# One low part of 1,024 columns per expert in place of two of 512, output products four pieces behind, four buffers of inner values

## Chip, core and metric

The kernel runs on one core of one Trainium2 chip. The metric is the device time of one execution in microseconds. The kernel before takes 719.13 us (median of 3 runs, 717.12 to 720.18).

## The reference

A block of a vision transformer over 4 images of 56x56 tokens with 64 channels, all in fp32:

```
h = windowed attention(x)            # 4x4 windows, shifted, 8 heads, softmax
h = concat(cls token, h)             # 3137 tokens an image
h = h + linear attention(layernorm(h))
y = layernorm(h)
scores = y @ Wg.T + bg               # 8 experts, the best 2 by softmax
for e in range(8):
    hid = relu(y @ W1[e].T + b1[e])  # 64 -> 256
    out += combine[..., e] * (hid @ W2[e].T + b2[e])   # 256 -> 64
h = h + out
```

Every expert is computed for every token; the two-of-eight choice enters as a weight.

## The kernel before, in words

Five engines run instruction streams of their own, written by hand, which meet only at counters (semaphores). The order on each engine is the order of the program text. Three stages follow one another: windowed attention (28 steps, to about 240 us), the linear attention's sums (to about 337 us), and the experts (from there to the end). The change touches the last alone.

**Precision.** Products run in fp16 on pairs of values: a high part (the value rounded to fp16) and a low part (what rounding left). A product of two such pairs takes three passes of TensorE, high x high, high x low, low x high.

**Rounds.** The experts work through 24 rounds of 512 tokens and a tail of 4 x 65. A round has 16 pieces (`CH`), numbered c; piece c is half m = c % 2 (`NM` = 2) of expert e = c // 2. `expert_blocks` (L365) gives every engine the same frame: for each piece the engine's `chunk`, then those steps of preparation for the next rounds that a table (L356 to L358) hangs on that piece: on VectorE selection and weights behind pieces 1 and 2, normalising behind 3, the sum with the mixed tokens behind 6, statistics behind 7 and 8, epsilon behind 9, gate scores and comparison behind 13 to 15; on TensorE the mixing behind 5, the transposes behind 8, the gate behind 11; on ScalarE the high part of normalised tokens behind 5, the copies of the transposed tokens (`columns`) behind 9; on GpSimd a constant behind 4, the low part of normalised tokens behind 5, the power for the deviation behind 10.

**A piece.**
1. TensorE, `hidden` (L1040): two products of 512 columns into a PSUM bank. `z_src` names it: bank 2*(e % 2)+m, so four banks serve two experts. It waits until the low part of the piece four before is done (`h_lo`, L1043).
2. ScalarE, L613: relu, written as fp16 to `hh[e % 2]`.
3. VectorE, L855: relu of the same bank less `hh`, written to `hl[e % 2]`: the low part. It waits for L613 and counts `h_lo` up by 1.
4. TensorE, `output` (L1048), `LAG` = 3 pieces later (`behind`, L400): for four groups of 128 tokens three products of 64 columns each into bank 4 or 5, with a bias product ahead at m = 0. It waits for the low part of its piece.
5. With an expert's second half done, ScalarE copies the sums (`ye`, L621), and GpSimd multiplies them by the token's weight (`yc`, L487) and adds them up (`acc`, L493); SyncE stores `acc` after the eighth expert.

`o_l`, a tile of 128 x 12,544 fp16, holds low parts of the attention's output; its last readers are the projections of the second stage (L945).

Of the kernel before, what the change touches and what calls it, by code (L numbers as in the profile page):

```python
# [7 lines left out]
P = 128  # L8
F32 = mybir.dt.float32
F16 = mybir.dt.float16  # L10
ALU = mybir.AluOpType
ACT = mybir.ActivationFunctionType
# [14 lines left out]
T = 512  # L27
# [4 lines left out]
E, HID = 8, 256  # L32
NM = HID // P
G1 = B * NB
CH = E * NM
LAG = 3
EPS = 1e-5
SCALE = 1.0 / float(np.sqrt(np.float32(C / NH)))
MASKED = -1e30
# [4 lines left out]
def swin_linattn_moe(nc, x, first, tables, late, ident, cls, f1, fb1, f2, fb2, out):  # L44
    ctx = ExitStack()
    with ctx:
        def sb(name, shape, dt=F32):
            return ctx.enter_context(nc.sbuf_tensor(name, shape, dt))

        def sem(name):  # L50
            return ctx.enter_context(nc.semaphore(name))
# [49 lines left out]
        o_l = sb("o_l", [P, B * TOK], F16)  # L101
# [27 lines left out]
        gcnt, gmx, gex = sb("gcnt", [P, NT * E]), sb("gmx", [P, NT]), sb("gex", [P, NT, E])  # L129
        gsum, grec = sb("gsum", [P, NT]), sb("grec", [P, NT])  # L130
        comb = [sb(f"comb{i}", [P, NT, E]) for i in range(2)]
        hh = [sb(f"hh{i}", [P, NM, T], F16) for i in range(2)]
        hl = [sb(f"hl{i}", [P, NM, T], F16) for i in range(2)]
        ye = [sb(f"ye{i}", [P, NT, C]) for i in range(2)]
        yc = sb("yc", [P, NT, C])
        acc = [sb(f"acc{i}", [P, NT, C]) for i in range(2)]
# [9 lines left out]
        def bank(i, n=1):  # L146
            return ps[:, 512 * i:512 * (i + n)]
# [15 lines left out]
        def z_src(e, m, n):  # L163
            return bank(2 * (e % 2) + m)[:, 0:n]

        def y_src(e, w, nt):
            return ps_ye[e % 2][0:w, 0:nt * C].rearrange("p (t c) -> p t c", c=C)
# [31 lines left out]
        S = {n: sem(n) for n in names}  # L199
# [54 lines left out]
        def past(g, n):  # L254

            return not isinstance(g, int) or g >= n
# [108 lines left out]
        def expert_blocks(engine, prep, body):  # L365

            full, tail = (P, NT), (TW, B)  # L370

            def prepare(piece, r, u):
                if not isinstance(r, int) or r <= G1:
                    piece(r, u, *(tail if isinstance(r, int) and r == G1 else full))

            def one(r, u, shape):
                for c in range(CH):
                    body(c, r, u, *shape)
                    for at, piece in prep:
                        if at % CH == c:  # L380
                            n = 1 - at // CH
                            prepare(piece, r + n, (u + n) % 2)
            for at, piece in prep:
                if at < CH:
                    prepare(piece, 0, 0)
            for at, piece in prep:
                if at < 0:
                    prepare(piece, 1, 1)
            for u in range(2):
                one(u, u, full)  # L390
            with engine.Fori(1, G1 // 2 - 1) as i:
                for u in range(2):
                    one(i * 2 + u, u, full)
            one(G1 - 2, 0, full)
            one(G1 - 1, 1, full)
            one(G1, 0, tail)
            for c in range(CH, CH + LAG):
                body(c, G1, 0, *tail)

        def behind(c, r, u, w, nt):  # L400

            c -= LAG
            if c >= 0:
                return c // NM, c % NM, r, u, w, nt
            return (c // NM + E, c % NM, r - 1, 1 - u, P, NT) if past(r, 1) else None
# [98 lines left out]
        def _(act):  # L504
# [104 lines left out]
            def chunk(c, r, u, w, nt):  # L609
                e, m, n = c // NM, c % NM, w * nt  # L610
                if e < E:
                    act.wait_ge(S["z_done"], r * CH + (c + 1))
                    nc.scalar.activation(hh[e % 2][:, m, 0:n], z_src(e, m, n), ACT.Relu).then_inc(S["h_hi"], 1)  # L613
                done = behind(c, r, u, w, nt)
                if done and done[1] == NM - 1:
                    f, _, q, _, w, nt = done
                    k = q * E + f
                    act.wait_ge(S["e_done"], k + 1)
                    if past(q, 1) or f >= 2:
                        act.wait_ge(S["yc_ready"], k - 1)  # L620
                    nc.scalar.activation(ye[f % 2][0:w, 0:nt, :], y_src(f, w, nt), ACT.Copy).then_inc(S["ye_ready"], 1)  # L621
            expert_blocks(act, [(HIGH, high), (COLUMNS, columns), (GEXP, gate_exp)], chunk)


        @block.vector
        def _(dve):
# [223 lines left out]

            def chunk(c, r, u, w, nt):
                e, m, n = c // NM, c % NM, w * nt
                if e < E:
                    dve.wait_ge(S["h_hi"], r * CH + (c + 1))
                    nc.vector.scalar_tensor_tensor(hl[e % 2][:, m, 0:n], z_src(e, m, n), 0.0, hh[e % 2][:, m, 0:n],  # L855
                                                   ALU.max, ALU.subtract).then_inc(S["h_lo"], 1)
            expert_blocks(dve, [(MIXED, mixed), (STATS, stats), (MOMENTS, moments), (EPSILON, epsilon), (NORMAL, normal),
                                (GSCORES, gate_scores), (COMPARE, compare), (AHEAD, ahead), (COUNT, count), (SELECT, select),
                                (TOTAL, total), (WEIGH, weigh)], chunk)


        @block.tensor
        def _(pe):
# [184 lines left out]
            def output(f, m, r, u, w, nt):  # L1048
                k = r * E + f
                if m == 0:  # L1050
                    if past(r, 1) or f >= 2:
                        pe.wait_ge(S["ye_ready"], k - 1)
                    nc.tensor.matmul(ps_ye[f % 2][:, 0:nt * C], one_rows[:, :],
                                     fb2_sb[:, None, f * C:(f + 1) * C].broadcast_to([P, nt, C]), start=True,
                                     stop=False, skip_group_check=True)
                pe.wait_ge(S["h_lo"], k * NM + (m + 1))
                for t in range(nt):
                    dst = ps_ye[f % 2][:, t * C:(t + 1) * C]
                    hi = hh[f % 2][:, m, t * w:t * w + P]
                    lo = hl[f % 2][:, m, t * w:t * w + P]  # L1060
                    nc.tensor.matmul(dst, hi, f2_h[:, f * NM + m, :], start=False, stop=False, skip_group_check=True)  # L1061
                    nc.tensor.matmul(dst, hi, f2_l[:, f * NM + m, :], start=False, stop=False, skip_group_check=True)  # L1062
                    ins = nc.tensor.matmul(dst, lo, f2_h[:, f * NM + m, :], start=False, stop=m == NM - 1, skip_group_check=True)  # L1063
                if m == NM - 1:
                    ins.then_inc(S["e_done"], 1)

            def chunk(c, r, u, w, nt):
                if c == 0:
                    pe.wait_ge(S["xb_ready"], r + 1)
                if c < CH:  # L1070
                    hidden(c, r, u, w * nt)
                ready = behind(c, r, u, w, nt)
                if ready:
                    output(*ready)
# [84 lines left out]
```

## Time and profile before

| | us |
|---|---|
| median of 3 runs | 719.13 |
| the profiled execution | 721.62 |
| its span | 719.8 |
| PE busy in the span | 630.3 (88%) |
| DVE busy | 599.5 (83%) |
| ACT busy | 504.3 (70%) |
| POOL busy | 513.5 (71%) |

PE is TensorE (PEld its weight loads), DVE VectorE, ACT ScalarE, POOL GpSimd. The shares are averages over three stages with different limits. The experts fill the right half of the span, so a reader looks at one round of them: which engine has no idle time there, and what the others wait for. Matmuls overlap in the records, so TensorE's busy time is not time at its peak; the start of one to the start of the next is the better measure. The same holds for VectorE and ScalarE, whose instructions overlap their successors slightly.

### The profile page before, as it was taken

Reading aid. Unit: us, or ns where it says so; the run is one execution under the profiler, and the core shown is the slowest. Engines: PE = TensorE matmul, PEld = TensorE weight load, DVE = VectorE, ACT = ScalarE, POOL = GpSimd, SP = SyncE. Lnnn points to the kernel's source line nnn. Section 1 sums busy time; section 2 is a strip of 40 time slices with the busy share of each in tenths; the row PEclk is TensorE's granted clock in tenths of the full one; section 3 lists DMA queues with packets and bytes.
Section 4 is the critical chain, followed back from the end, with each engine's and each line's share of the span. In section 5 each row is a group of like instructions: output and inputs, shape, how many; then the busy total and the mean of one; then the engine's idle time right before and its main releaser. Section 6 shows DMA issues by size and latency. Waiting matters only on the chain.

```text
span 719.8 us, 40430 instructions
## 1 busy us (share of the span) xinstructions
PE 630.3 (88%) x16428; PEld 483.3 (67%) x16428; DVE 599.5 (83%) x1787; ACT 504.3 (70%) x1132; POOL 513.5 (71%) x694
## 2 busy tenths in 40 slices
PE   3698999999999757756999999999999999999995
PEld 2587887888788756644666666666666666666665
DVE  3564677877978399955999999999999999999993
ACT  3665588878976244432788887888878888878884
POOL 5454467757664166632888888888888888888887
PEclk9999967757666555555999999999999999999998
DMA  6122212111200000000000000000000000000000
GB/s 177 30 68 68 68 38 69 40 45 39 63 20 15 4 1 1 0 1 1 10 10 10 8 7 13 9 7 7 7 7 15 7 7 7 7 15 7 9 10 13
DMA packets 22366, 16.97 MB, mean 24 GB/s; under 512 B 14377, under 2 KB 20010, under 8 KB 22314
## 3 DMA queue, kind: packets, MB, share of 16 engines
q1 hardware_dynamic: 22314, 16.27, 8.6%
q8 instruction: 33, 0.54, 0.3%
q14 instruction: 19, 0.16, 0.1%
HBM read 9.84 MB, written 3.21 MB: 18 GB/s over the span
## 4 chain that ended last, share of the span: by engine, by line
PE 34%; POOL 25%; issue 16%; DVE 14%; ACT 7%; POOLq 1%; DMA 1%; SPq 0%; ACTq 0%; DVEq 0%
POOL yc L487 12%; POOL acc L493 10%; PE ps L909 9%; PE ps L922 9%; DVE ln_n L325 4%; PE ps L893 4%; DVE hl L855 2%; POOL xt L335 2%; DVE smax L301 2%; PE ps L874 2%; ACT hh L613 2%; DVE h L735 1%; ACT ye L621 1%; ACT xa L602 1%; PE ps L876 1%
## 5 line engine op out<-in xcount | busy, mean ns | idle before, releaser
L855 DVE SCALAR_TENSOR_TENSOR hl<-ps,hh 128x512 f16<-128x512 f32 (+1 forms) x400 | 258.8, 666 | 6.1 <-ACT hh L613 2.7
L613 ACT ACTIVATE hh<-ps 128x512 f16<-128x512 f32 (+1 forms) x400 | 232.9, 587 | 37.7 <-PE ps L1046 37.2
L1061 PEld LDWEIGHTS ps<-f_h,hh 128*128 128x128 f16 x1600 | 147.4, 98 | 75.7 <-DVE hl L855 38.3
L1061 PE MATMUL ps<-f_h,hh 128*128 128x64 f16 x1600 | 181.9, 193 | 17.5 <-DVE hl L855 17.5
L1063 PE MATMUL ps<-f_h,hl 128*128 128x64 f16 x1600 | 182.0, 193 | 0.0
L1062 PE MATMUL ps<-f_l,hh 128*128 128x64 f16 x1600 | 182.0, 193 | 0.0
L1062 PEld LDWEIGHTS ps<-f_l,hh 128*128 128x128 f16 x1600 | 143.9, 98 | 19.9
L1045 PE MATMUL ps<-xa,w_h 128*128 128x512 f16 (+1 forms) x400 | 151.2, 378 | 0.0
L487 POOL TENSOR_TENSOR yc<-ye,comb 128x256 f32<-128x256 f32 (+1 forms) x200 | 130.5, 652 | 29.0 <-ACT ye L621 11.2
L1046 PE MATMUL ps<-xb,w_l 128*128 128x512 f16 (+1 forms) x400 | 150.9, 377 | 0.0
L1063 PEld LDWEIGHTS ps<-f_h,hl 128*128 128x128 f16 x1600 | 144.2, 98 | 0.0
L493 POOL TENSOR_TENSOR acc<-acc,yc 128x256 f32<-128x256 f32 (+1 forms) x175 | 128.7, 736 | 13.7
L319 POOL TENSOR_TENSOR ln_r<-ln_v,half_neg 128x4 f32<-128x4 f32 (+1 forms) x50 | 50.8, 1016 | 40.3 <-DVE ln_v L315 40.3
L621 ACT ACTIVATE ye<-ps 128x256 f32<-128x256 f32 (+1 forms) x200 | 75.7, 378 | 2.9 <-POOL yc L487 2.1
L529 ACT ACTIVATE spread_buf<-q_s,first_consts 128x448 f16<-128x448 f16 x112 | 65.7, 657 | 15.9 <-DVE q_s L681 15.9
L922 PE MATMUL ps<-px,spread_buf 64*64 64x32 f16 x3136 | 71.8, 195 | 2.7 <-issue 2.7
L909 PEld LDWEIGHTS ps<-k_h,spread_buf 64*64 64x64 f16 x1568 | 67.6, 131 | 9.3 <-issue 9.2
L922 PEld LDWEIGHTS ps<-px,spread_buf 64*64 64x64 f16 x3136 | 68.6, 130 | 3.4 <-issue 2.9
L909 PE MATMUL ps<-k_h,spread_buf 64*64 64x16 f16 x1568 | 70.1, 186 | 0.0
L909 PE MATMUL ps<-k_l,spread_buf 64*64 64x16 f16 x1568 | 69.3, 185 | 0.0
L909 PEld LDWEIGHTS ps<-k_l,spread_buf 64*64 64x64 f16 x1568 | 67.9, 131 | 0.0
L652 DVE SCALAR_TENSOR_TENSOR sc<-ps,score_tables 128x448 f32<-128x448 f32 x28 | 17.5, 625 | 59.5 <-PE ps L909 59.5
(148 smaller groups left out, 1402.2 us busy)
## 6 DMA issues: line engine op xcount, KB each, us to landing
xf<-in_x SPq DMA_DIRECT2D x24, 224.0 KB, 3.7
xv<-xs SPq DMA_DIRECT2D x28, 112.0 KB, 2.0
out_dram<-acc SPq DMA_DIRECT2D x24, 128.0 KB, 2.0
stage<-in_f SPq DMA_DIRECT2D x12, 128.0 KB, 3.2
xf<-in_x SPq DMA_DIRECT2D x8, 112.0 KB, 2.7
stage<-in_fb SPq DMA_DIRECT2D x4, 128.0 KB, 3.3
late_consts<-in_late SPq DMA_DIRECT2D x1, 357.0 KB
score_tables<-in_tables SPq DMA_DIRECT2D x1, 344.0 KB, 5.4
```

What stands on the lines that cost most here:

```text
L487: nc.gpsimd.tensor_tensor(yc[0:w, 0:nt, :], ye[e % 2][0:w, 0:nt, :], comb[u][0:w, 0:nt, e:e + 1].broadcast_to([w, nt, C]), ALU.mult).then_ ...
L493: nc.gpsimd.tensor_tensor(acc[u][0:w, 0:nt, :], first, yc[0:w, 0:nt, :], ALU.add).then_inc(S["acc_ready"], 1)
L613: nc.scalar.activation(hh[e % 2][:, m, 0:n], z_src(e, m, n), ACT.Relu).then_inc(S["h_hi"], 1)
L621: nc.scalar.activation(ye[f % 2][0:w, 0:nt, :], y_src(f, w, nt), ACT.Copy).then_inc(S["ye_ready"], 1)
L855: nc.vector.scalar_tensor_tensor(hl[e % 2][:, m, 0:n], z_src(e, m, n), 0.0, hh[e % 2][:, m, 0:n], ALU.max, ALU.subtract).then_inc(S["h_lo" ...
L909: ins = nc.tensor.matmul(ps_s[u % 2][rows, cols], q, k[rows, cols], start=k is k_h, stop=k is k_l)
L922: ins = nc.tensor.matmul(ps_o[u % 2][rows, n * 2 * WIN:(n + 1) * 2 * WIN], v_block(u % 2, rows, n, a), probs, start=k == 0, stop=k == 3)
L1045: nc.tensor.matmul(z_src(e, m, n), w1_h[:, cols], xa[u][:, 0:n], start=True, stop=False)
L1046: nc.tensor.matmul(z_src(e, m, n), w1_l[:, cols], xb[u][:, 0:n], start=False, stop=True).then_inc(S["z_done"], 1)
L1061: nc.tensor.matmul(dst, hi, f2_h[:, f * NM + m, :], start=False, stop=False, skip_group_check=True)
L1062: nc.tensor.matmul(dst, hi, f2_l[:, f * NM + m, :], start=False, stop=False, skip_group_check=True)
L1063: ins = nc.tensor.matmul(dst, lo, f2_h[:, f * NM + m, :], start=False, stop=m == NM - 1, skip_group_check=True)
```

## The change

VectorE makes the low part of an expert in one instruction, over both banks (1,024 columns), behind the expert's second piece, and counts `h_lo` up by 2. Inner values have four buffers of each kind, taken from `o_l` (elements of 1,024 columns, eight in all). The output products and what follows them run four pieces behind the hidden products in place of three. The waits of TensorE keep their text.

```
-LAG = 3
+LAG = 4
...
-        hh = [sb(f"hh{i}", [P, NM, T], F16) for i in range(2)]
-        hl = [sb(f"hl{i}", [P, NM, T], F16) for i in range(2)]
+        hh, hl = ([o_l[:, i * NM * T:(i + 1) * NM * T].rearrange("p (m n) -> p m n", m=NM) for i in range(first, first + 4)]
+                  for first in (0, 4))
...
-                    nc.scalar.activation(hh[e % 2][:, m, 0:n], z_src(e, m, n), ACT.Relu).then_inc(S["h_hi"], 1)
+                    nc.scalar.activation(hh[e % 4][:, m, 0:n], z_src(e, m, n), ACT.Relu).then_inc(S["h_hi"], 1)
...
-                if e < E:
+                if e < E and m == NM - 1:
                     dve.wait_ge(S["h_hi"], r * CH + (c + 1))
-                    nc.vector.scalar_tensor_tensor(hl[e % 2][:, m, 0:n], z_src(e, m, n), 0.0, hh[e % 2][:, m, 0:n],
-                                                   ALU.max, ALU.subtract).then_inc(S["h_lo"], 1)
+                    z = bank(2 * (e % 2), NM).rearrange("p (m n) -> p m n", m=NM)[:, :, 0:n]
+                    nc.vector.scalar_tensor_tensor(hl[e % 4][:, :, 0:n], z, 0.0, hh[e % 4][:, :, 0:n],
+                                                   ALU.max, ALU.subtract).then_inc(S["h_lo"], NM)
...
-                    hi = hh[f % 2][:, m, t * w:t * w + P]
-                    lo = hl[f % 2][:, m, t * w:t * w + P]
+                    hi = hh[f % 4][:, m, t * w:t * w + P]
+                    lo = hl[f % 4][:, m, t * w:t * w + P]
```

## Rows read from the trace of the kernel before

**Rows 1.** Busy time by engine in one round (windows); (x) counts instructions, PEclk granted clock.
```profile
core 0: us, PE busy (x) PEld busy (x) DVE busy (x) ACT busy (x) POOL busy (x), PEclk, DMA share, GB/s
515.17:530.27 15.10, 14.39 (x254) 10.13 (x253) 14.76 (x42) 12.27 (x29) 13.34 (x20) 1.00 0.04 9
```

**Rows 2.** Low parts: costliest groups of the page; then source line L855, min/median/max.
```profile
L855 DVE SCALAR_TENSOR_TENSOR hl<-ps,hh 128x512 f16<-128x512 f32 (+1 forms) x400 | 258.8, 666 | 6.1 <-ACT hh L613 2.7
...
L855 DVE SCALAR_TENSOR_TENSOR hl<-ps,hh x400: 410/675/693, 338.8 to 710.6; 128x512 f16<-128x512 f32 x128, 128x260 f16<-128x260 f32 x6
```

**Rows 3.** Timeline of VectorE: start us, duration us, line, operation; idle before in brackets.
```profile
514.86 2.80 DVE L855 SCALAR_TENSOR_TENSOR hl<-ps,hh 128x512 f16<-128x512 f32 x4
517.57 0.18 DVE L805 TENSOR_TENSOR gs<-ps,late_consts 128x32 f32<-128x32 f32 x1
...
521.62 0.17 DVE L835 SCALAR_TENSOR_TENSOR gex<-gcnt,gex 128x32 f32<-128x32 f32 x1
...
523.12 0.68 DVE L855 SCALAR_TENSOR_TENSOR hl<-ps,hh 128x512 f16<-128x512 f32 x1
523.72 1.28 DVE L325 TENSOR_SCALAR ln_n<-h,ln_m,ln_r 128x64 f32<-128x64 f32 x4
524.92 1.87 DVE L855 SCALAR_TENSOR_TENSOR hl<-ps,hh 128x512 f16<-128x512 f32 x3
526.72 0.41 DVE L785 TENSOR_TENSOR h<-ps,res 128x256 f32<-128x256 f32 x1
...
529.62 0.32 DVE L315 TENSOR_SCALAR ln_v<-ln_m 128x4 f32<-128x4 f32 x1
529.95 2.04 DVE L855 SCALAR_TENSOR_TENSOR hl<-ps,hh 128x512 f16<-128x512 f32 x3
...
702.03 0.75 DVE L855 SCALAR_TENSOR_TENSOR hl<-ps,hh 128x260 f16<-128x260 f32 x2
```

**Rows 4.** Timeline of TensorE's weight loads, one wait.
```profile
523.85 0.10 PEld L1061 LDWEIGHTS ps<-f_h,hh 128*128 128x128 f16 x1 [0.24 <-DVE hl L855]
```

**Rows 5.** Timeline of GpSimd, same round.
```profile
515.17 0.62 POOL L487 TENSOR_TENSOR yc<-ye,comb 128x256 f32<-128x256 f32 x1 [0.35 <-ACT ye L621]
...
522.53 0.62 POOL L487 TENSOR_TENSOR yc<-ye,comb 128x256 f32<-128x256 f32 x1
...
524.10 0.63 POOL L487 TENSOR_TENSOR yc<-ye,comb 128x256 f32<-128x256 f32 x1
524.93 0.72 POOL L493 TENSOR_TENSOR acc<-h,yc 128x256 f32<-128x256 f32 x1 [0.21 <-POOL yc L487]
...
530.27 0.62 POOL L487 TENSOR_TENSOR yc<-ye,comb 128x256 f32<-128x256 f32 x1 [0.35 <-ACT ye L621]
```

**Rows 6.** Timeline of TensorE's products, same round.
```profile
527.01 0.40 PE L1028 MATMUL ps<-id_h,xt 128*128 128x128 f16 x4
527.25 0.38 PE L1045 MATMUL ps<-xa,w_h 128*128 128x512 f16 x1
527.46 0.38 PE L1046 MATMUL ps<-xb,w_l 128*128 128x512 f16 x1
...
528.14 0.38 PE L1045 MATMUL ps<-xa,w_h 128*128 128x512 f16 x1
...
528.92 0.38 PE L1045 MATMUL ps<-xa,w_h 128*128 128x512 f16 x1
...
530.02 0.38 PE L1045 MATMUL ps<-xa,w_h 128*128 128x512 f16 x1
```

**Rows 7.** Timeline of ScalarE, same round.
```profile
527.88 0.60 ACT L613 ACTIVATE hh<-ps 128x512 f16<-128x512 f32 x1 [0.36 <-PE ps L1046]
528.37 0.59 ACT L602 ACTIVATE xa<-ps 128x512 f16<-128x512 f16 x1
528.85 0.58 ACT L603 ACTIVATE xb<-ps 64x512 f16<-64x512 f16 x1
529.33 0.59 ACT L613 ACTIVATE hh<-ps 128x512 f16<-128x512 f32 x1
529.81 0.38 ACT L621 ACTIVATE ye<-ps 128x256 f32<-128x256 f32 x1
530.07 1.17 ACT L613 ACTIVATE hh<-ps 128x512 f16<-128x512 f32 x2
```

## The prediction

> **What bounds the kernel now.** I read the busy time of one round first, then the page's costliest groups, then the timelines of VectorE, TensorE, ScalarE and GpSimd over that round, and the waits beside their rows.
>
> In one round (512 tokens, 16 pieces) of 15.10 us VectorE is busy for 14.76, TensorE 14.39, GpSimd 13.34, ScalarE 12.27 [rows 1]. A low part of 128x512 lasts 675 ns, and its engine sat idle before 400 of them for 6.1 us together [rows 2], so VectorE is the bound. Three in a row take 1.87 us, so they start (1.87-0.675)/2 = 0.60 us apart [rows 3]: a duration of 0.675 overlaps its successor by 0.075. TensorE waits for low parts (0.24 us at 523.85 [rows 4]). GpSimd is close behind: its waits in the round are 0.35 and 0.21 us [rows 5], so by itself it would need about 14.54.
>
> The round's length is from GpSimd, where the row that ends a wait for ScalarE stands at 515.17 and again at 530.27 [rows 5]. The first low part of the first round starts at 338.8 and the first of the tail at 702.03 [rows 2, 3]: 363.2 us, 24 rounds of 15.13. Whatever a round gains or loses comes 24 times.
>
> **What the change removes and adds.**
>
> *VectorE.* Per expert, two low parts (2 x 0.60 = 1.20 us of the engine's order) become one of 1,024 columns. No row shows it. The row's shapes, 410 ns at the shortest (260 columns) and 675 (512), give 1.05 ns a column, so 1,024 columns last 0.675+0.54 = 1.21 us and start the next thing after 1.21-0.075 = 1.13 [rows 2, 3]. Bounds: 1.07 (512 columns' worth more without any fixed part of its own) and 1.35 (two instructions' durations, if reading across two banks cost something). I take 1.21/1.13, which is on the line of the two shapes. Gain: 0.07 us an expert, 8 x 0.07 = 0.56 us a round, 13 us over 24 rounds, if VectorE stayed the bound. The work between low parts is unchanged, but it now stands only behind odd pieces. Start to start, less 0.60 for each low part between [rows 3]: behind low part 0 (selection and weights) 521.62 to 523.12, 1.50-0.60 = 0.90; behind 1 (normalising) 523.72 to 524.92, 1.20; behind 2 and 3 together, 526.72 to 529.62, 2.90-3x0.60 = 1.10; behind 4, 529.62 to 529.95, 0.33; behind 5 nothing; behind 6 and 7 together, 517.57 to 521.62, 4.05-4x0.60 = 1.65. Sum 5.18. VectorE alone: before 9.60+5.18 = 14.78 (the observed 15.10 has 0.3 of waits), after 8x1.13+5.18 = 14.22.
>
> *The wait that grows.* The hidden products of expert f+2 overwrite the two banks of expert f, and wait for its low parts. Before, each piece freed its own bank: from a low part over the product four pieces on to its low part are 0.15+0.21+0.42+0.60+0.02+0.675 = 2.08 us, against the 3.78 that four pieces last, so 1.7 us of slack hid it. Now both banks come free only at the end of one long instruction, and that instruction can start only when ScalarE has done the second piece. The ring from the end of low part f to the end of low part f+2: TensorE's next product 0.15 (weights 0.05 after the low part at 523.12+0.68, plus a load of 0.10 [rows 3, 4]); hidden product, bias and output products 0.89 (527.25 to 528.14 [rows 6]); first half of the second hidden product 0.21 (527.25 to 527.46); from its second half to ScalarE 0.42 (527.46 to 527.88 [rows 6, 7]); ScalarE 0.60; to VectorE 0.02 (529.33+0.60 to 529.95 [rows 3, 7]); the low part 1.21. Sum 3.50 us for two experts. Queued behind this wait on TensorE are all output products, and behind VectorE's wait its gating and layer-norm work.
>
> Per pair of experts VectorE itself needs: 0 to 2, 2.03+2.33 = 4.36; 2 to 4, 2x1.13+1.10 = 3.36; 4 to 6, 2x1.13+0.33 = 2.59; 6 to 8, 2.26+1.65 = 3.91. The ring replaces the smaller numbers:
> - 2 to 4: the transposes of the next round stand between pieces 8 and 9 on TensorE, 0.24 us (527.01 to 527.25 [rows 6]), inside the ring: 3.74.
> - 4 to 6: TensorE starts hidden piece 12 not at 0.15 behind low part 4 but at 0.20: from low part 2 it needs 0.15 + two pairs of pieces at 1.67 (527.25 to 528.92) + 0.24 + 0.21 of gate products (528.92 to 530.02 less 0.89) [rows 6] = 3.94 against 3.74. So 3.55. ScalarE's copies of the next tokens stand here too: from the start of piece 9's relu 0.48+0.26 (output copy, which now comes ahead of them) +0.48+0.48 to piece 10, then 0.48+0.60+0.02+1.21 [rows 7] = 4.01 to the end of low part 5; the relu started 1.83 before low part 4's end, so this is 2.2 behind it; low part 6 is then due at 3.35, no more than the ring.
> - 0 to 2 and 6 to 8 stay VectorE's; the ring from 7 over the round's end adds 0.02.
>
> Round: 4.36+3.74+3.55+3.91+0.02 = 15.58, against 15.10. VectorE's 0.56 is gained, then about 1.3 us of waiting for ScalarE is added in the two quiet pairs.
>
> By the Trainium skill, VectorE: DVE Perf Modes (The TRN2 errata), an instruction from PSUM takes 120 cycles beside its columns and one large tile pays a fixed cost once: 0.125 us an expert, an estimate of 24 us over the kernel, where the rows' spacing gives 13. It speaks for the rival below that is faster. By the Trainium skill, Perfetto Trace Analysis (Matmuls), product groups should rotate through banks so that emptying one overlaps the next group; this trace does that bank by bank, and a pair of banks freed together rotates at half the grain, in line with the ring.
>
> *Output products one piece later.* They wait for the same low part as the hidden product just ahead of them, so TensorE's 0.24 and longer waits there go, and what is late next is the hidden product: no gain of its own. On ScalarE the output copy moves from even to odd pieces, counted above. On GpSimd expert 0 of a round is combined behind piece 5 instead of 4, and the low part of the normalised tokens behind it. By the order of its work (1.57 us an expert, 522.53 to 524.10 [rows 5]) it then ends about 0 to 0.2 us after TensorE is ready to transpose; I take 0.07 a round, on the ring: 15.65.
>
> *Four buffers of inner values.* They lie in an attention tile whose last readers run before the experts; they add no instruction and no transfer, and nothing waited for the two buffers but through the banks. Cost nothing; bounds +-0.05 us a round. Stores (128 KB each) are asynchronous and unchanged.
>
> *Ends.* One more piece runs after the last: GpSimd closes the kernel, its first combination of the tail comes up to one piece (0.8) later but it is behind by then; I take +0.5, between 0 and 1.
>
> Sum: 24 x (15.65-15.10) = 13.2, +0.5 = 13.7 on the profiled execution's 721.62 (span 719.8): 735.3. That execution is 2.5 above the median of 719.13, so **733**.
>
> **Rivals.**
> - *VectorE's saving arrives (faster).* The ring is shorter than summed, because TensorE runs ahead or latencies overlap. For it: VectorE is 98% busy, and its own need falls to 14.22. Against: in pair 4 to 6 it has 0.33 of other work to hide a ring of 3.5. GpSimd's 14.54 is the next floor: 24 x -0.56 = -13.4, so 706; if half arrives, 712. Chance 0.19.
> - *They cancel (same).* Ring 3.36 in both quiet pairs (transposes overlapped): 4.36+3.36+3.4+3.91 = 15.03 to 15.2, 717 to 722. Chance 0.14.
> - *Slower still.* The long instruction costs 1.35, or GpSimd's late tokens hold the transposes by 0.2 to 0.4 in the ring; each 0.1 stands twice in the two ring-bound pairs: 15.9 to 16.2, 738 to 746. Chance 0.15.
> - *The change does not do what it says:* the count of low parts would stay 400; the wait on piece c+1 at odd c alone excludes it.
>
> **How the numbers follow.** Forecast case (15.4 to 15.8 a round, 727 to 737) 0.52, slower still 0.15, same 0.14, faster 0.19. A measurement here tells 0.5% (3.6 us) from no change. Slower 0.67, same 0.14, faster 0.19. The likeliest case's own range is 727 to 737; for 8 in 10 it reaches to 711 and 743, leaving out the full saving and the worst pile-up.
>
> **What would show it.** Low parts: 200, 1.21 us each for 1,024 columns (1.35 and the bank crossing costs). VectorE idle of about 1.3 us a round, put down to ScalarE's relu, at low parts 4, 5 and 6 (pieces 9 to 13); if those waits are absent, the ring is wrong. TensorE's waits for low parts at the hidden product (L1045) where there were none, none at the first output product. Rounds of 15.65; under 15.0 and the forecast is wrong, with GpSimd then without waits. Busy time of TensorE and GpSimd as before. TensorE's clock stays at its full level, as in this round [rows 1]; a lower one would make the comparison another.

## The result, and the profile after

The changed kernel takes 756.33 us (median of 4 runs, 753.09 to 756.66) against 719.08 for the kernel before beside it: a ratio of 1.0511, 95% interval [1.0474, 1.0548]. It is 37 us slower; 733 was predicted, with a range that ended at 743.

The profiled execution has a span of 751.3 us. Its two stages ahead of the experts happened to be shorter (the first low part starts at 333.5, not at 338.8), with the same code. From the first low part to the end are 417.8 us, before 719.8-338.8 = 381.0: the experts cost 36.8 more, and that is all of it. In the table further on this length is given for each kernel.

The page's costliest groups of the kernel after, to be read against [rows 2] (here `o_l` stands for `hh` and `hl`, whose buffers lie in it):

```profile
L613 ACT ACTIVATE o_l<-ps 128x512 f16<-128x512 f32 (+1 forms) x400 | 230.0, 589 | 71.3 <-PE ps L1047 66.4
L856 DVE SCALAR_TENSOR_TENSOR o_l<-ps,o_l 128x1024 f16<-128x1024 f32 (+1 forms) x200 | 239.6, 1198 | 22.9 <-ACT o_l L613 21.4
L1046 PE MATMUL ps<-xa,w_h 128*128 128x512 f16 (+1 forms) x400 | 152.0, 380 | 48.6 <-DVE o_l L856 48.5
...
L487 POOL TENSOR_TENSOR yc<-ye,comb 128x256 f32<-128x256 f32 (+1 forms) x200 | 126.4, 632 | 62.1 <-ACT ye L621 51.6
```

The low parts are 200, and the engine waits 22.9 us before them in place of 6.1. TensorE waits 48.5 us for them at the hidden product (L1046), where no wait stood before. ScalarE waits for TensorE, and GpSimd 51.6 us for ScalarE's output copy: the engine that had hardly a gap now has many.

One round of the kernel after by engine (windows), from the low part of expert 0 to the next one; it answers to [rows 1]:

```profile
515.86:532.50 16.64, 14.66 (x253) 10.42 (x252) 15.68 (x35) 12.49 (x28) 13.36 (x20) 1.00 0.04 8
```

A round lasts 16.64 us for 15.10, 1.54 more, and 24 x 1.54 = 37. TensorE's clock is at its full level as before. VectorE is busy for 15.68 us of it, 0.92 *more* than in a round before, though it makes eight low parts fewer (35 instructions in the stretch for 42). The timeline of VectorE in that round, against [rows 3] (start, duration, line; idle before it in brackets):

```profile
515.86 1.21 DVE L856 SCALAR_TENSOR_TENSOR o_l<-ps,o_l 128x1024 f16<-128x1024 f32 x1
516.99 0.38 DVE L835 SCALAR_TENSOR_TENSOR gex<-gcnt,gex 128x32 f32<-128x32 f32 x1
...
518.01 1.22 DVE L856 SCALAR_TENSOR_TENSOR o_l<-ps,o_l 128x1024 f16<-128x1024 f32 x1
519.15 0.48 DVE L325 TENSOR_SCALAR ln_n<-h,ln_m,ln_r 128x64 f32<-128x64 f32 x1
519.55 0.76 DVE L325 TENSOR_SCALAR ln_n<-h,ln_m,ln_r 128x64 f32<-128x64 f32 x1
520.23 0.66 DVE L325 TENSOR_SCALAR ln_n<-h,ln_m,ln_r 128x64 f32<-128x64 f32 x1
520.80 0.30 DVE L325 TENSOR_SCALAR ln_n<-h,ln_m,ln_r 128x64 f32<-128x64 f32 x1
521.03 1.21 DVE L856 SCALAR_TENSOR_TENSOR o_l<-ps,o_l 128x1024 f16<-128x1024 f32 x1
522.16 0.41 DVE L785 TENSOR_TENSOR h<-ps,res 128x256 f32<-128x256 f32 x1
522.63 1.23 DVE L856 SCALAR_TENSOR_TENSOR o_l<-ps,o_l 128x1024 f16<-128x1024 f32 x1
...
524.75 1.23 DVE L856 SCALAR_TENSOR_TENSOR o_l<-ps,o_l 128x1024 f16<-128x1024 f32 x1
525.89 0.56 DVE L315 TENSOR_SCALAR ln_v<-ln_m 128x4 f32<-128x4 f32 x1
526.95 1.22 DVE L856 SCALAR_TENSOR_TENSOR o_l<-ps,o_l 128x1024 f16<-128x1024 f32 x1 [0.49 <-ACT o_l L613]
528.37 1.23 DVE L856 SCALAR_TENSOR_TENSOR o_l<-ps,o_l 128x1024 f16<-128x1024 f32 x1 [0.20 <-ACT o_l L613]
...
530.28 0.51 DVE L819 TENSOR_TENSOR gex<-gs,gmx 128x32 f32<-128x32 f32 x1
...
531.04 1.21 DVE L856 SCALAR_TENSOR_TENSOR o_l<-ps,o_l 128x1024 f16<-128x1024 f32 x1
532.17 0.41 DVE L827 TENSOR_REDUCE gcnt<-gcmp 128x32 f32<-128x256 f32 x1
532.50 1.21 DVE L856 SCALAR_TENSOR_TENSOR o_l<-ps,o_l 128x1024 f16<-128x1024 f32 x1
```

The low parts, expert 0 to expert 0, start 2.15, 3.02, 1.60, 2.12, 2.20, 1.42, 2.67 and 1.46 us apart. By pairs, measured beside predicted: 0 to 2, 5.17 beside 4.36; 2 to 4, 3.72 beside 3.74 (3.81 with the 0.07 for GpSimd's lateness); 4 to 6, 3.62 beside 3.55; 6 to 8, 4.13 beside 3.91. So the two pairs that the ring of waits binds came out as summed, and the two that are VectorE's own work did not. The largest piece is normalising: 519.15 to 521.03 is 1.88 us, where 1.20 was taken from [rows 3].

GpSimd in the same stretch:

```profile
518.85 0.73 POOL L493 TENSOR_TENSOR acc<-acc,yc 128x256 f32<-128x256 f32 x1
519.53 0.72 POOL L469 TENSOR_TENSOR res<-res,cvec  x1
520.22 0.62 POOL L487 TENSOR_TENSOR yc<-ye,comb 128x256 f32<-128x256 f32 x1
521.04 0.72 POOL L493 TENSOR_TENSOR acc<-h,yc 128x256 f32<-128x256 f32 x1 [0.20 <-POOL yc L487]
```

The first three normalising instructions end at 519.63, 520.31 and 520.89; GpSimd's end at 519.58, 520.25 and 520.84. The fourth, in GpSimd's gap of 0.20, lasts 0.30. In the round before, the four taken singly:

```profile
523.72 0.30 DVE L325 TENSOR_SCALAR ln_n<-h,ln_m,ln_r 128x64 f32<-128x64 f32 x1
523.94 0.30 DVE L325 TENSOR_SCALAR ln_n<-h,ln_m,ln_r 128x64 f32<-128x64 f32 x1
524.16 0.61 DVE L325 TENSOR_SCALAR ln_n<-h,ln_m,ln_r 128x64 f32<-128x64 f32 x1
```

There one of them is held, to 524.77, 0.04 after GpSimd's instruction of 524.10 [rows 5]; the two ahead of it run free, since GpSimd had a gap ahead of that instruction. After the change the constant (`res`, L469) and the multiplication for expert 0 follow GpSimd's addition with no gap, and three are held. Over the stretch from 345 to 690 us the same instruction takes 546 ns in the mean for 381 before, so this round is no exception. By the Trainium skill, SBUF — State Buffer (Who interferes with whom), a two-port VectorE instruction and a GpSimd one exclude each other for a whole instruction, and whoever issues first holds the other up; the ends above agree with it, 0.04 to 0.06 us apart. The low part itself, which reads one operand from PSUM, keeps 1.22 us beside GpSimd's instructions: the median of the 200 is 1.224 and the longest 1.226.

### The profile page after: what moved, and what is told of

Same layout as the page of the kernel before. It is cut to its first block, busy times and chain, and to the rows that moved or that the text cites. A ratio compares the mean times of both kernels' runs of the same rounds, so it can differ in the third digit from the quotient of the medians.

```text
span 751.3 us, 40280 instructions
## 1 busy us (share of the span) xinstructions
PE 631.2 (84%) x16428; PEld 484.9 (65%) x16428; DVE 618.7 (82%) x1587; ACT 510.1 (68%) x1132; POOL 512.8 (68%) x694
## 4 chain that ended last, share of the span: by engine, by line
PE 44%; DVE 26%; issue 18%; ACT 7%; POOL 2%; DMA 1%; DVEq 1%; ACTq 0%; SPq 0%; POOLq 0%
PE ps L923 9%; DVE o_l L856 8%; PE ps L910 8%; DVE ln_n L325 6%; PE ps L1046 5%; PE ps L1047 4%; ACT o_l L613 4%; PE ps L894 3%; DVE smax L301 2%; PE ps L875 2%; PE ps L1062 2%; PE ps L1064 2%; PE ps L1063 2%; DVE h L735 1%; ACT xb L603 1%
## 5 line engine op out<-in xcount | busy, mean ns | idle before, releaser
L613 ACT ACTIVATE o_l<-ps 128x512 f16<-128x512 f32 (+1 forms) x400 | 230.0, 589 | 71.3 <-PE ps L1047 66.4
L856 DVE SCALAR_TENSOR_TENSOR o_l<-ps,o_l 128x1024 f16<-128x1024 f32 (+1 forms) x200 | 239.6, 1198 | 22.9 <-ACT o_l L613 21.4
L1046 PE MATMUL ps<-xa,w_h 128*128 128x512 f16 (+1 forms) x400 | 152.0, 380 | 48.6 <-DVE o_l L856 48.5
L1064 PE MATMUL ps<-f_h,o_l 128*128 128x64 f16 x1600 | 182.0, 193 | 0.0
L1063 PE MATMUL ps<-f_l,o_l 128*128 128x64 f16 x1600 | 182.0, 193 | 0.0
L1062 PE MATMUL ps<-f_h,o_l 128*128 128x64 f16 x1600 | 181.7, 193 | 0.0
L1062 PEld LDWEIGHTS ps<-f_h,o_l 128*128 128x128 f16 x1600 | 148.2, 98 | 45.4 <-DVE o_l L856 0.2
L487 POOL TENSOR_TENSOR yc<-ye,comb 128x256 f32<-128x256 f32 (+1 forms) x200 | 126.4, 632 | 62.1 <-ACT ye L621 51.6
L1063 PEld LDWEIGHTS ps<-f_l,o_l 128*128 128x128 f16 x1600 | 143.8, 98 | 24.8
L1064 PEld LDWEIGHTS ps<-f_h,o_l 128*128 128x128 f16 x1600 | 144.2, 98 | 0.0
L493 POOL TENSOR_TENSOR acc<-acc,yc 128x256 f32<-128x256 f32 (+1 forms) x175 | 132.2, 755 | 13.7
L1046 PEld LDWEIGHTS ps<-xa,w_h 128*128 128x128 f16 x400 | 39.1, 98 | 58.9 <-DVE o_l L856 57.6
L325 DVE TENSOR_SCALAR ln_n<-h,ln_m,ln_r 128x64 f32<-128x64 f32 (+1 forms) x200 | 72.0, 420 | 2.4 <-POOL ln_r L319 2.4
L910 PEld LDWEIGHTS ps<-k_h,spread_buf 64*64 64x64 f16 x1568 | 63.0, 125 | 9.2 <-issue 9.2
L910 PE MATMUL ps<-k_h,spread_buf 64*64 64x16 f16 x1568 | 65.6, 182 | 0.1
```

The costliest lines, as they stand in the source:

```text
L325: ins = nc.vector.tensor_scalar(ln_n[u][0:w, t, :], src[:, t, :], ln_m[u][0:w, t, 0:1], ln_r[u][0:w, t:t + 1], ALU.subtract, ALU.mult)
L487: nc.gpsimd.tensor_tensor(yc[0:w, 0:nt, :], ye[e % 2][0:w, 0:nt, :], comb[u][0:w, 0:nt, e:e + 1].broadcast_to([w, nt, C]), ALU.mult).then_ ...
L493: nc.gpsimd.tensor_tensor(acc[u][0:w, 0:nt, :], first, yc[0:w, 0:nt, :], ALU.add).then_inc(S["acc_ready"], 1)
L613: nc.scalar.activation(hh[e % 4][:, m, 0:n], z_src(e, m, n), ACT.Relu).then_inc(S["h_hi"], 1)
L856: nc.vector.scalar_tensor_tensor(hl[e % 4][:, :, 0:n], z, 0.0, hh[e % 4][:, :, 0:n], ALU.max, ALU.subtract).then_inc(S["h_lo"], NM)
L910: ins = nc.tensor.matmul(ps_s[u % 2][rows, cols], q, k[rows, cols], start=k is k_h, stop=k is k_l)
```

## The experiments

The experts' stage is the span less the start of the first low part, from one profiled execution each. Its length is the better number here: the stages ahead of it, with the same code, lasted from 333.5 to 345.3 us in these executions. TensorE's granted clock was 1.00 from 345 to 690 us in every one of them.

| kernel | median us | ratio to before | experts' stage us |
|---|---|---|---|
| before | 719 to 720 | 1 | 381.0 |
| after | 756.3 | 1.051 [1.047, 1.055] | 417.8 |
| lag4_two | 731.1 | 1.014 [1.008, 1.021] | 389.4 |
| two_at_odd | 747.0 | 1.039 [1.034, 1.044] | 403.7 |
| const_later | 759.0 | 1.054 [1.051, 1.056] | 421.9 |
| lag3_one | 775.6 | 1.080 [1.073, 1.087] | 434.9 |
| before_small | 698.5 | 0.968 [0.962, 0.974] | 358.1 |
| after_small | 723.3 | 1.005 [1.001, 1.008] | 383.4 |
| lag4_two_small | 692.1 | 0.958 [0.952, 0.965] | 352.4 |
| quiet_small | 720.9 | 1.002 [1.000, 1.005] | 382.0 |
| busy_small | 710.4 | 0.985 [0.980, 0.990] | 368.8 |
| odd_small | 708.8 | 0.984 [0.978, 0.990] | 369.6 |
| norm_act | 721.5 | 1.003 [0.999, 1.006] | 380.5 |
| eps_act | 721.9 | 1.003 [1.000, 1.005] | 380.9 |
| const_cut | 712.9 | 0.990 [0.984, 0.996] | 375.6 |
| const_cut_eps | 716.5 | 0.997 [0.993, 1.000] | 376.2 |
| after_const_cut | 752.0 | 1.047 [1.042, 1.052] | 409.7 |
| cand | 746.7 | 1.040 [1.033, 1.047] | 407.8 |

### The parts of the change

**lag4_two**: the change with the low parts as before.

```
-                if e < E and m == NM - 1:
+                if e < E:
...
+                    nc.vector.scalar_tensor_tensor(hl[e % 4][:, m, 0:n], z_src(e, m, n), 0.0, hh[e % 4][:, m, 0:n],
+                                                   ALU.max, ALU.subtract).then_inc(S["h_lo"], 1)
```

> The changed kernel's four buffers and distance of four pieces, but with VectorE's two low parts of 512 columns, each behind its own piece. Theory A (two causes: the two banks of an expert come free together after one long instruction, 0.5 us a round; and VectorE's normalising instructions run beside a closed row of GpSimd instructions and last 0.6 longer, 0.9 us a round with the smaller ones): the ring is gone, so 719 if the second cause goes with it, up to 735 if GpSimd's new order alone brings it. Rival B (the distance of four pieces or the buffers' place cost the time): 750 or more. A's mark in the trace: the four normalising instructions sum to 1.3 us (gone) or 1.9 (stays).

731.1: distance and buffers together cost 11 of the 37 us by the medians, 8 by the stage. Its timeline of VectorE:

```profile
515.72 1.77 DVE L325 TENSOR_SCALAR ln_n<-h,ln_m,ln_r 128x64 f32<-128x64 f32 x4
...
524.97 0.89 DVE L813 TENSOR_TENSOR gcmp<-gs 128x256 f32<-128x256 f32 x1
...
531.14 1.77 DVE L325 TENSOR_SCALAR ln_n<-h,ln_m,ln_r 128x64 f32<-128x64 f32 x4
```

A round is 531.14-515.72 = 15.42. VectorE has no wait at all before low parts here; normalising lasts 1.77 for 1.28 and the comparison 0.89 for 0.66 (0.42 where nothing stands beside it). My reading is that the later distance moves GpSimd's order against VectorE's and that this is the whole cost; lag4_two_small below bears it out, where the cost is gone with GpSimd's load. Rival B falls.

**two_at_odd**: two low parts of 512, both behind the second piece.

```
+                    for j in range(NM):
+                        nc.vector.scalar_tensor_tensor(hl[e % 4][:, j, 0:n], z_src(e, j, n), 0.0, hh[e % 4][:, j, 0:n],
+                                                       ALU.max, ALU.subtract).then_inc(S["h_lo"], 1)
```

> The changed kernel, but the low part of an expert is two instructions of 512 columns, one after the other, both behind the second piece, each freeing its own bank. VectorE's order is as coarse as in the changed kernel and 0.07 us an expert longer. Theory A: the first bank comes free 0.5 us earlier, the ring falls from 3.50 to 2.97 us, the quiet pairs lose their waits; round 14.8 to 15.3 plus whatever the contention adds (0 to 0.9): 720 to 742. Rival C (not the banks but VectorE's coarse order behind odd pieces costs the time, with output products and gating late): as the changed kernel or slower, 756 to 762.

747.0, 9 us less than with one of 1,024 and the stage 14 us shorter, though VectorE's work is 0.07 us an expert longer. Releasing the first bank earlier is worth more than the merge saves. It is 5 above theory A's range and 9 below rival C's, so this run does not decide between them: the coarse order behind odd pieces must cost something too (odd_small below). Normalising lasted 1.88 in one round here, so the contention stayed as well.

**lag3_one**: `LAG = 3`, one low part.

> The changed kernel with the output products three pieces behind, as before the change, and the one low part of 1,024 columns. Theory A: the first output product of an expert (0.46 us) now waits for the long low part ahead of the hidden product that waits for the same, so the ring grows from 3.50 to 3.85 us in the two quiet pairs, +17 us, less up to 15 where GpSimd's order is again that of the kernel before: 750 to 773. Rival B (the distance of four is what costs): 719 to 735.

775.6, just over theory A's 773, and far from rival B. With the longer low part the distance of four is needed: the stage is 17 us longer with three, as the ring's 0.35 in two pairs said. The up to 15 us that GpSimd's old order was to give back did not come: normalising lasts 1.76 here too, so it is not the distance alone that brings it.

**const_later**: `CONST = -11` for -12.

> The changed kernel with one step moved: GpSimd adds the constant to the residual rows behind piece 5, after its combination of expert 0, instead of behind piece 4. This opens a gap of one semaphore between its instructions while VectorE normalises, as the kernel before had. Theory A: the four normalising instructions fall from 1.96 to 1.3 us and they stand on the path: 24 x 0.6 = 14 us less, 742; the ring's part stays. Rival D (the slow normalising is a result of the bank wait's timing and not of that order): 756, no change.

759.0: a miss. Normalising fell only to 1.68, and two new costs came, as the timeline of VectorE shows:

```profile
521.66 0.77 DVE L813 TENSOR_TENSOR gcmp<-gs 128x256 f32<-128x256 f32 x1
...
527.86 1.68 DVE L325 TENSOR_SCALAR ln_n<-h,ln_m,ln_r 128x64 f32<-128x64 f32 x4
...
531.20 0.42 DVE L785 TENSOR_TENSOR h<-ps,res 128x256 f32<-128x256 f32 x1 [0.54 <-POOL res L469]
```

The comparison rose from 0.42 to 0.77, and the sum with the mixed tokens waits 0.54 for the constant. GpSimd has an instruction nearly everywhere in the round, so moving one moves the contention and does not remove it. Rival D is not borne out either: the durations did change with GpSimd's order.

### Without GpSimd beside VectorE

The three `_small` kernels cut GpSimd's two combining instructions to 4 of 64 channels and leave the others out:

```
-                                        comb[u][0:w, 0:nt, e:e + 1].broadcast_to([w, nt, C]), ALU.mult).then_inc(S["yc_ready"], 1)
+                                        comb[u][0:w, 0:nt, e:e + 1].broadcast_to([w, nt, 4]), ALU.mult).then_inc(S["yc_ready"], 1)
```

> The kernel before with GpSimd's two combining instructions (multiply by the weight, add up) over 4 of 64 channels instead of all; the other channels are left out. GpSimd is then idle most of a round and can hardly stand beside VectorE's instructions. Theory A: VectorE's order alone, with its instructions at their shortest (comparison 0.42 for 0.66, weights 0.19 for 0.36, epsilon 0.19 for 0.32): 0.5 us a round less, and some 6 us less at the end, where GpSimd's instructions close the kernel: 702, between 696 and 710. It is the measure for the next two.

> The changed kernel with the same cut of GpSimd's combining to 4 of 64 channels. Theory A: the contention goes (normalising 1.28 us, not 1.96), the ring stays: round 15.58 as the prediction's sum without GpSimd, 1.07 less than the changed kernel's 16.65: 756-26-6 = 724, that is 22 above the kernel before with the same cut. Rival D (contention is a consequence, the waits for the banks are all of the cause): 745 or more. Rival E (contention is all of the cause): 700, level with the kernel before with the same cut or below it by the saved 13.

> Two low parts of 512 columns, distance four, four buffers, and the same cut of GpSimd's combining. Theory A: without GpSimd beside it nothing is left of the 11 us that the distance of four cost: level with the kernel before with the same cut, within 4 us, or below it by up to 7 (VectorE's waits of 0.3 us a round gone). If it stays 10 above, the distance costs by itself.

698.5, 723.3 and 692.1, against 702, 724 and within 4 or up to 7 below: all three as theory A said. Rivals D and E fall. A round, as the mean of 24, is 14.35 us in the kernel before with the cut and 15.37 in the changed one. One round of the latter:

```profile
515.39 1.23 DVE L857 SCALAR_TENSOR_TENSOR o_l<-ps,o_l 128x1024 f16<-128x1024 f32 x1
...
517.58 1.22 DVE L857 SCALAR_TENSOR_TENSOR o_l<-ps,o_l 128x1024 f16<-128x1024 f32 x1 [0.89 <-ACT o_l L614]
519.00 1.23 DVE L857 SCALAR_TENSOR_TENSOR o_l<-ps,o_l 128x1024 f16<-128x1024 f32 x1 [0.20 <-ACT o_l L614]
...
526.02 1.12 DVE L325 TENSOR_SCALAR ln_n<-h,ln_m,ln_r 128x64 f32<-128x64 f32 x4
...
530.78 1.23 DVE L857 SCALAR_TENSOR_TENSOR o_l<-ps,o_l 128x1024 f16<-128x1024 f32 x1
```

It lasts 15.39; normalising at 526.02 takes 1.12, and the waits for the relu, 0.89 and 0.20 us, stand at low parts 5 and 6, two of the three where the prediction put them. Its low parts of experts 4, 6, 0, 2 and again 4 start at 515.39, 519.00, 522.82, 527.06 and 530.78: 3.61, 3.82, 4.24 and 3.72 apart, beside the prediction's 3.55, 3.91, 4.36 and 3.74. With the cut the change costs 24.8 us (25.3 in the stage); with GpSimd's full work 37. So some 25 us come with the change even then, and 12 only with GpSimd's full work. The 25 are more than the 13.7 of the prediction's sum, though the changed round is near its 15.58: the prediction took the round before as 15.10, and with GpSimd's load off that one is shorter as well.

Of 1.28 us a round between 15.39 and the 14.11 of two parts (lag4_two_small), the merges give back 8 x 0.07 = 0.56, and the waits for the relu take 1.09, less 0.14 that were there. Another piece was not foreseen. VectorE's small instructions depend on each other, and each waits about 0.1 us for the one before it unless a low part stands between them. With two parts it does. Rows of both, two parts first:

```profile
515.96 0.19 DVE L836 SCALAR_TENSOR_TENSOR gex<-gcnt,gex 128x32 f32<-128x32 f32 x1
...
516.66 0.18 DVE L841 TENSOR_REDUCE gsum<-gex 128x4 f32<-128x32 f32 x1
...
517.30 0.69 DVE L856 SCALAR_TENSOR_TENSOR o_l<-ps,o_l 128x512 f16<-128x512 f32 x1
```

```profile
523.95 0.18 DVE L836 SCALAR_TENSOR_TENSOR gex<-gcnt,gex 128x32 f32<-128x32 f32 x1
524.17 0.19 DVE L841 TENSOR_REDUCE gsum<-gex 128x4 f32<-128x32 f32 x1
...
524.88 1.22 DVE L857 SCALAR_TENSOR_TENSOR o_l<-ps,o_l 128x1024 f16<-128x1024 f32 x1
```

From 515.96 to 517.30, less one low part of 0.60, is 0.74 us; from 523.95 to 524.88 is 0.93. The statistics (0.80, then 0.98) and the gate's comparison (1.10, then 1.22) go the same way: 0.49 us a round in all. The remaining 0.4 I put down to small waits at the other low parts; that is not shown.

### Where in the round the merge costs

Both kernels merge four of the eight experts, the others keep two parts, on the base of lag4_two_small (stage 352.4):

```
+                if e < E and e in (3, 4, 5, 6):      # quiet_small; (0, 1, 2, 7) in busy_small
+                    if m == NM - 1:
...
+                elif e < E:
```

> Distance four, four buffers, GpSimd's combining cut to 4 of 64 channels (the other channels are left out); one low part of 1,024 columns only for experts 3, 4, 5 and 6, behind which VectorE has least other work, two of 512 for the others. Measure: all in two parts 692, all in one 723. Theory A (a ring of 3.50 us binds where VectorE's own need for two experts is below it, that is here): nearly all of the 31 us and the 6 that the other merges save: 715 to 726. Rival F (the cost is spread evenly over the merges): half, 707.

> As the run above, but one low part for experts 7, 0, 1 and 2, behind which VectorE has 0.9 us and more to do, two for the others. Theory A: the ring is covered there, the merges save 4 x 0.067 us a round: 6 less than 692, 684 to 692. Rival F: half of the 31, 707.

> Two low parts of 512 one after the other behind the second piece, each freeing its bank, with the same cut of GpSimd's combining. Against 723 for the one of 1,024 it tells how much of the cost is the late release of the first bank. Theory A: the ring falls from 3.50 to 2.97, VectorE's own need rises by 0.07 an expert; some of the two quiet pairs' waits remain: 700 to 714. If it stays at 723 or above, the cost is the coarse order behind odd pieces alone.

quiet_small's stage is 29.6 us longer than with no merge; merging all costs 31.0. As expected, merging there alone brings nearly the whole cost. busy_small is a miss: 16.4 longer, where 6 shorter was expected, and its median of 710.4 is near rival F's 707. The two halves sum to 46.0 and not to 31.0: the costs do not add, and merging where VectorE is busy is not free either. Its timeline of VectorE:

```profile
517.27 0.69 DVE L862 SCALAR_TENSOR_TENSOR o_l<-ps,o_l 128x512 f16<-128x512 f32 x1 [0.57 <-ACT o_l L614]
...
526.69 1.21 DVE L858 SCALAR_TENSOR_TENSOR o_l<-ps,o_l 128x1024 f16<-128x1024 f32 x1
```

The wait of 0.57 us for the relu is at piece 10, of an expert that is *not* merged. TensorE's piece 8 waits for the merged low part 2 (526.69 to 527.90), the transposes and ScalarE's copies of the next tokens come behind it, and piece 10's relu last. In the pair 2 to 4 the ring with the transposes in it (3.74) is above what VectorE needs, as the prediction's own sum has it; the classing of expert 2 as covered was wrong. With no merge a wait of 0.14 us stands there, so this is 0.43 of the 0.65 by which the mean round is longer; the rest is not divided. odd_small, 708.8, is within 700 to 714. Its stage is 17.2 us longer than with no merge: that is the coarse order behind odd pieces, with two instructions. One instruction in their place adds 13.8: what the late release of the first bank costs, less what the merge saves (13 by the spacing).

### What bounded the kernel before

Two kernels from the one before move work from VectorE to ScalarE. norm_act:

```
+                for t in range(nt):
+                    ins = nc.scalar.activation(ln_n[u][0:w, t, :], h2[u][0:w, t, :], ACT.Identity,
+                                               bias=ln_b[u][0:w, t:t + 1], scale=ln_r[u][0:w, t:t + 1])
+                ins.then_inc(S["lnorm"], 1)
```

> The kernel before, but the four normalising instructions of the experts' stage run on ScalarE (scale and bias a token); VectorE only makes the bias, 4 columns, 0.2 us. Theory A: VectorE is the bound and loses 1.2-0.2 = 1.0 us a round; GpSimd's own order, 14.5 us a round, is next: 24 x 0.5 = 12 us less, 708, between 703 and 716. If ScalarE's four instructions (about 1 us ahead of the relu of piece 6) are late for the low parts, 719 or more.

eps_act moves `ln_v = variance + EPS` to ScalarE:

> The kernel before, with one small instruction of the experts' layer norm (variance plus epsilon, 4 columns, 0.33 us of VectorE's order a round) made on ScalarE behind piece 10. Theory A: VectorE is the bound of a round and nothing else is added to a ring that binds: 24 x 0.3 = 7 us less, 709 to 715; GpSimd, 14.5 us a round, is not reached. If GpSimd's order or contention takes it back, 719.

721.5 and 721.9, both at the kernel before: two misses of the same kind. VectorE's timeline, norm_act first, then eps_act:

```profile
525.51 0.69 DVE L864 SCALAR_TENSOR_TENSOR hl<-ps,hh 128x512 f16<-128x512 f32 x1 [1.24 <-ACT hh L620]
```

```profile
529.02 0.69 DVE L861 SCALAR_TENSOR_TENSOR hl<-ps,hh 128x512 f16<-128x512 f32 x1 [0.25 <-ACT hh L621]
529.95 0.69 DVE L861 SCALAR_TENSOR_TENSOR hl<-ps,hh 128x512 f16<-128x512 f32 x1 [0.23 <-ACT hh L621]
```

And ScalarE's timeline of eps_act:

```profile
529.13 0.30 ACT L610 ACTIVATE ln_v<-ln_m,eps_t 128x4 f32<-128x4 f32 x1
529.32 1.07 ACT L621 ACTIVATE hh<-ps 128x512 f16<-128x512 f32 x2
```

What was taken away came back as waits for the relu: 1.24 us in one piece where ScalarE now normalises ahead of it; 0.25 at piece 10, whose relu stands behind the copies of the next tokens; and 0.23 at piece 11, whose relu now stands behind the moved epsilon, which takes 0.19 (529.13 to 529.32). Epsilon on VectorE had filled the first gap; the second is in the main a price of the move. So neither kernel shows what less work for VectorE alone would bring. Then GpSimd, whose constant is added to 4 of 64 channels in the next two, the others left out:

> The kernel before with GpSimd's constant added to 4 of 64 channels (the other channels are left out), 0.55 us of its order a round. Theory G (a round of the kernel before closes through GpSimd: eleven us of its own order to the low part of the tokens, then transposes, relu, copies and the output copy back to it, 4 us; VectorE alone was not the bound): 0.3 to 0.5 us a round less, 708 to 713. Theory H (VectorE alone is the bound): 719, but for a little contention.

> The same cut, and the epsilon instruction on ScalarE, which by itself gained nothing (721.9). Theory G: both loops are shorter, so now VectorE's 0.3 counts too: 700 to 708, below the kernel with the cut alone. Theory H: 712, as that instruction alone should have brought.

const_cut's stage is 5.4 us shorter, 712.9 as theory G had it. That does not yet make rival H fall, for the held epsilon is freed with it: its median falls from 323 to 153 ns, and in const_cut's timeline of VectorE the next low part starts 0.10 us behind it, in [rows 3] 0.33.

```profile
524.90 0.15 DVE L315 TENSOR_SCALAR ln_v<-ln_m 128x4 f32<-128x4 f32 x1
525.00 2.79 DVE L855 SCALAR_TENSOR_TENSOR hl<-ps,hh 128x512 f16<-128x512 f32 x4
```

24 x 0.23 = 5.5 us is the whole gain, so VectorE as the bound with a little contention explains const_cut as well. What speaks for GpSimd's loop are the waits. TensorE's transposes wait for GpSimd's low part of the tokens by 0.2 us a round in the kernel before and in eps_act, by 1.0 in norm_act, and not at all in const_cut; and GpSimd's own waits are the same in the first three. On top of const_cut epsilon's move brings nothing (376.2 for 375.6), where theory G wanted 5 us more; VectorE's new wait of 0.24 there is at piece 11, behind the moved instruction. My reading, argued from these waits and not shown by a run of its own, is that two loops of nearly one length closed a round of the kernel before: GpSimd's eleven us up to the tokens' low part, then transposes, relu, copies and output copy back to it; and VectorE's own order. const_cut shortened both.

**after_const_cut**: the constant cut in the changed kernel.

> The changed kernel with the same cut of the constant. GpSimd is not the bound there; the constant stands beside VectorE's normalising and holds one of its four instructions for 0.4 us, which are on the path. Contention by whole instructions: normalising falls from 1.96 to about 1.5, 756-10 = 746. If the next GpSimd instruction takes its place at once, 752 or more.

752.0; the stage is 8.1 us shorter. The timeline of VectorE has the normalising at

```profile
519.73 1.56 DVE L325 TENSOR_SCALAR ln_n<-h,ln_m,ln_r 128x64 f32<-128x64 f32 x4
```

1.56 us for 1.96, the expected 0.4 from one GpSimd instruction, and a round is 0.34 shorter in the mean: 24 x 0.34 = 8. The medians differ by only 4 us: 752.0 is what was expected for the case that the next GpSimd instruction takes the place of the one cut, and 6 above the 746 of the other. In its profiled execution the stages ahead were longer by 3.9 (337.4 for 333.5). So one GpSimd instruction taken away shortens the VectorE instructions beside it by 0.4, and by the stage that reaches the time; the medians show half of it.

**cand**, a full kernel meant to gain: epsilon on ScalarE, `CONST = -10`, `MIXED = -8`.

> A full kernel, from the one before: epsilon on ScalarE, and GpSimd's constant behind piece 6 instead of 4, so that it stands in the part of the round in which GpSimd waits for ScalarE; VectorE's sum with the mixed tokens moves from behind piece 6 to behind 8. Theory G: GpSimd's loop is shorter by the 0.35 us it waited, VectorE's by 0.33: 8 us less, 711; if the new places bring contention, 719.

746.7, 27 us slower: the largest miss. Timelines of VectorE, then ScalarE:

```profile
524.15 0.42 DVE L793 TENSOR_TENSOR h<-ps,res 128x256 f32<-128x256 f32 x1 [0.72 <-POOL res L471]
```

```profile
526.14 0.30 ACT L610 ACTIVATE ln_v<-ln_m,eps_t 128x4 f32<-128x4 f32 x1 [0.82 <-DVE ln_m L310]
```

VectorE waits 0.72 us for the constant, which is now behind expert 1 on GpSimd, and ScalarE 0.82 for the moments, which are behind that sum; the relu of piece 11 is queued there. No version that computes the whole result beat the kernel before.

## Why the prediction was wrong

**Direction and the ring: right.** The ring of the two banks was named as the cost, with its place. Its terms: low part 1.21 predicted, 1.22 measured; pairs 3.74 and 3.55 predicted, 3.72 and 3.62 measured. TensorE's waits moved to the hidden product, and the first output product of an expert has none. quiet_small shows the cost where the ring was to bind; busy_small shows 16.4 us also where it was not to, so the ring's place was drawn too narrowly.

**The step that failed: "The work between low parts is unchanged, but it now stands only behind odd pieces."** That work was put at 5.18 us a round with durations of [rows 3]. In the round shown above it takes, start to start less 1.13: 1.02 (selection and weights), 1.88 (normalising), 0.47 (sum with the mixed tokens), 0.98 (statistics), 0.48 (epsilon, with the low part's overlap), 1.53 (gate) and 0.33 (count): 6.7. The instructions are the same; the durations were not theirs but those of their neighbours on GpSimd, and waits on each other that a low part had filled. On the path that is +0.81 in the pair 0 to 2 and +0.22 in 6 to 8: 24 x 1.0 = 24 us, the whole miss. The largest part of it, normalising with 0.68, is contention with GpSimd (after_const_cut, after_small); the small instructions' waits on each other stay with GpSimd's load off. Nor was contention all that was left out: with GpSimd's combining cut the change still costs 24.8 us, where the sum had 13.7.

**"It then ends about 0 to 0.2 us after TensorE is ready to transpose": the wrong consequence of a right reading.** I had followed the constant and expert 0's combination to their new order on GpSimd, and asked only whether the transposes would be late. They were not. What the new order did was to close the gaps beside the normalising, though not it alone: at the old distance, in lag3_one, normalising is held as well.

**Waits for the relu: smaller than forecast.** 0.49 and 0.20 us at low parts 5 and 6, not 1.3: the longer epsilon and normalising fill what would have been idle.

**"VectorE is the bound": half right.** Its 98% busy and its missing waits were read rightly, but norm_act and eps_act gained nothing: their waits moved to ScalarE's relu. The rival that was faster had 24 x 0.56 = 13 us from VectorE's saving; that it would not have come whole even without the ring is likely from these waits and not shown, as no run makes VectorE's work shorter and leaves the rest.

**The rival "slower still"** named 0.2 to 0.4 us of GpSimd's lateness or a low part of 1.35. Neither happened; its time (738 to 746) was nearer, for another reason, and still short.

**The rule on fixed costs** (the Trainium skill, VectorE: DVE Perf Modes, The TRN2 errata) would have the merge save an estimated 0.125 us an expert. From the merged low part to the next instruction are 1.14 us (518.01 to 519.15), for 1.20 of two: 0.06. The trace decides: instructions overlap in order, so a merge saves the spacing's fixed part and not the duration's.

What stays open: which of the two loops bounded the kernel before; how the 12 us that come only with GpSimd's full work divide between held instructions and GpSimd's order as a bound; after_const_cut ties 8 of its stage's us to one instruction, no run takes the holding away and leaves GpSimd's work.

## What to carry to other kernels

A merge of two instructions saves their spacing, here 0.06 us, and costs the earlier release of the first half's buffer; sum the ring from the last reader of a buffer to its next last reader, with the merged duration in it, and compare it with the period of each pair, not with the mean. When a change shifts one engine's order against another's, take the durations of instructions that can hold each other up (here VectorE's and GpSimd's) from both ends: alone, and held by one neighbour each. An engine without idle time is not for that reason the one to relieve: first see what it would wait for if it were faster.

## What had not been expected of the hardware

- The same VectorE instruction (128x64, fp32 to fp32, two scalars a row) lasts 0.30 us alone and 0.48 to 0.76 beside GpSimd, ending 0.04 to 0.06 us after GpSimd's instruction does; one of 128x32 lasts 0.18 or 0.51.
- GpSimd's work costs the kernel before 21 us (719.5 to 698.5 with the combining cut), the changed kernel 33 and lag4_two 39, for the same GpSimd instructions; in each of them the time of the kernel's last additions is included.
- The two stages ahead of the experts, with the same code, lasted 333.5 to 345.3 us in one execution each: a spread of 12 us, a third of what the change costs. Single spans of this kernel do not tell a few us; the stage's own length does.
